# Three orders turned round in a gated linear attention stage, and a value projection one level sooner

**Trace summary.** The page is one execution under the profiler, slowest core; times in us unless marked ns, Lnnn a source line. Parts: engine busy times, 40 slices in busy tenths (PEclk is TensorE's granted clock), DMA queues, the critical chain, the costliest instruction groups (busy, mean ns, idle before and its releaser), DMA issues. The chain is left out here.

```text
span 1353.0 us, 48897 instructions
## 1 busy us (share of the span) xinstructions
PE 1277.9 (94%) x20656; PEld 1038.2 (77%) x20656; DVE 1008.3 (75%) x2129; ACT 823.7 (61%) x1536; POOL 860.8 (64%) x953
## 2 busy tenths in 40 slices
PE   5999999999999999999999988999999999999997
PEld 4787888787787787887887877777777777777775
DVE  4768789788888888887987885787666666666664
ACT  4456666656757557556666555666666666666664
POOL 5455476467457458457557575667777677767775
PEclk9889999999999999999999898999999999999999
DMA  8000000000000000000000000000000000000000
GB/s 238 16 3 4 3 4 3 3 3 4 3 3 3 4 3 4 3 3 3 4 3 3 3 3 1 1 8 8 9 8 9 9 9 8 17 8 9 9 8 16
DMA packets 18105, 15.78 MB, mean 12 GB/s; under 512 B 2800, under 2 KB 15456, under 8 KB 17888
## 3 DMA queue, kind: packets, MB, share of 16 engines
q1 hardware_dynamic: 17888, 12.65, 3.3%
HBM read 8.45 MB, written 4.19 MB: 9 GB/s over the span
## 5 line engine op out<-in xcount | busy, mean ns | idle before, releaser
L1399 POOL TENSOR_TENSOR HGL<-HG,HGH 128x512 fp32r<-128x512 f32 x224 | 289.9, 1298 | 148.1 <-ACT HGH L1335 146.7
L1018 DVE TENSOR_TENSOR Z<-Z,TT 128x512 f32<-128x512 f32 x384 | 284.4, 780 | 72.3 <-PE L L741 54.6
L1435 DVE TENSOR_TENSOR TU<-SG,U 128x512 f32<-128x512 f32 x176 | 120.2, 683 | 125.6 <-PE U L320 65.1
L1379 ACT ACTIVATE SG<-G 128x512 f32<-128x512 f32 x224 | 133.1, 594 | 112.9 <-PE G L320 112.8
L1335 ACT ACTIVATE HGH<-HG 128x512 fp32r<-128x512 f32 x224 | 140.6, 627 | 37.1 <-DVE HG L1439 36.0
L1439 DVE TENSOR_TENSOR HG<-TU,C 128x512 f32<-128x512 f32 x176 | 120.9, 687 | 6.1
L738 PEld LDWEIGHTS L<-Z 64*64 64x64 f32 x6144 | 102.7, 138 | 24.1 <-DVE Z L1018 20.5
L943 POOL TENSOR_TENSOR Z<-Z,AL 128x512 f32<-128x512 f32 x64 | 89.4, 1407 | 49.2 <-ACT AL L836 25.0
L822 ACT ACTIVATE Z<-PJ 128x512 f32<-128x512 f32 x64 | 38.4, 601 | 130.5 <-PE PJ L320 130.5
L738 PE MATMUL L<-Z 64*64 64x32 f32 x6144 | 113.8, 224 | 3.6 <-DVE Z L1018 3.4
L1043 DVE COPY_PREDICATED AC<-MASK,L 128x512 f32<-128x512 uint32 x128 | 109.7, 857 | 0.0
(11 more groups left out here) (191 smaller groups left out, 3214.2 us busy)
## 6 DMA issues: line engine op xcount, KB each, us to landing
out<-X SPq DMA_DIRECT2D x16, 256.0 KB, 2.3
GUR<-in_L_ffn_w_gate SPq DMA_DIRECT2D x1, 704.0 KB, 16.7
GUR<-in_L_ffn_w_up SPq DMA_DIRECT2D x1, 704.0 KB, 6.8
WD<-in_L_ffn_w_down SPq DMA_DIRECT2D x1, 704.0 KB, 4.5
X<-in_L_attn_x SPq DMA_DIRECT2D x2, 256.0 KB, 3.6
Z<-in_L_attn_Wk SPq DMA_DIRECT2D x1, 256.0 KB, 3.0
Z<-in_L_attn_Wa SPq DMA_DIRECT2D x1, 256.0 KB, 3.9
Z<-in_L_attn_Wq SPq DMA_DIRECT2D x1, 256.0 KB, 4.1
```

The costliest lines, as they stand in the source:

```text
L1018: nc.vector.tensor_tensor(z, z, run, ALU.mult).then_inc(s.up, 1)
L1379: nc.scalar.activation(SG[0:rows, n % 2, :], G[n % 2][0:rows, :], ACT.Silu).then_inc(s.silu_done, 1)
L1399: nc.gpsimd.tensor_tensor(HGL[0:rows, n % RING, :], HG[0:rows, n % RING, :], HGH[0:rows, n % RING, :].bitcast(F32), ALU.subtract).then_inc ...
L1435: nc.vector.tensor_tensor(TU[:, n % 2, :], SG[:, n % 2, :], U[n % 2][:, :], ALU.mult).then_inc(s.tu_done, 1)
```

**Timings so far.**

- time, median of 3 runs (lowest, highest): 1348.57 us (1347.86, 1352.82)
- the profiled execution: its time, its span: 1354.74 us, 1353.0 us
- granted TensorE clock, mean: 0.983
- TensorE matmul busy: 1277.9 us (94%)
- VectorE busy: 1008.3 us (75%)
- ScalarE busy: 823.7 us (61%)
- GpSimd busy: 860.8 us (64%)

**Task.**

```python
q, k, v = heads(xn @ Wq), heads(xn @ Wk), heads(xn @ Wv)
alpha = sigmoid(heads(xn @ Wa + ba))
k = k / maximum(norm(k), 1e-12)
def step(S, inp):
    q_t, k_t, v_t, a_t = inp
    S = a_t[..., None] * S + k_t[..., None] * v_t[..., None, :]
    return S, einsum('bhji,bhj->bhi', S, q_t)
out = moveaxis(scan(step, S0, (q, k, v, alpha))) .reshape(B, T, 512) @ Wo + residual
```

**Patch.** Four edits. ScalarE's Square of the keys reads the copied keys in Z instead of the PSUM bank, behind a wait for the copy, and the bank counts as read after the Copy; a semaphore of its own, `k_squared`, tells TensorE of the square. GpSimd makes the key norms of the second half before its gate products. ScalarE places the last level of the second half behind the gates taken beside that level. The fourth projection of values moves from beside level 0 of the second half to level 6 of the first, and VectorE's scaling of it with it.

```diff
-                      (0, 6): [("o", -1, 1), ("v", 0, 2), ("t", 1, 0)],
-                      (1, 0): [("r", 0, 0), ("v", 0, 3), ("r", 0, 1)],
+                      (0, 6): [("o", -1, 1), ("v", 0, 2), ("v", 0, 3), ("t", 1, 0)],
+                      (1, 0): [("r", 0, 0), ("r", 0, 1)],
...
                         elif kind == "s":
-                            pe.wait_ge(s.act_evac, nth_taken["k", g, n])
+                            pe.wait_ge(s.k_squared, g * NP_ + n + 1)
...
                         if kind == "k":
-                            nc.scalar.activation(Z[:, n, K, 0:GT], bank[:, :], ACT.Copy)
-                            last = nc.scalar.activation(KSQ[:, n % 2, :], bank[:, :], ACT.Square)
+                            nc.scalar.activation(Z[:, n, K, 0:GT], bank[:, :], ACT.Copy).then_inc(s.act_evac, 1)
+                            act.wait_ge(s.act_evac, nth_taken[it])
+                            nc.scalar.activation(KSQ[:, n % 2, :], Z[:, n, K, 0:GT], ACT.Square).then_inc(s.k_squared, 1)
+                            return
...
                         if l == NL - 1:
                             place(g, c, BLOCKS)
-                            place(g, c, l)
+                            if c == 0:
+                                place(g, c, l)
                         for it in plan[g, c, l]:
                             if (c, l) == (1, BLOCKS) and it[0] == "a":
                                 spread(g, c)
                             take(it)
                         if (g, c, l) == (NG - 1, 1, BLOCKS):
                             spread(g, c)
+                        if (c, l) == (1, NL - 1):
+                            place(g, c, l)
...
+                        key_norms(g, 1)
                         gate_products(g, 1)
-                        key_norms(g, 1)
                         one_run(g, 2)
                         one_run(g, 3)
...
                         if (c, l) == (1, 0):
-                            scale_values(g, 3)
                             if g == NG - 1:
...
                         elif (c, l) == (0, 6):
                             scale_values(g, 1)
                             scale_values(g, 2)
+                            scale_values(g, 3)
```

More of the change, by code:

```diff
@@ L105, in __init__ @@
         self.guh_ready = sem("guh_ready")
+        self.k_squared = sem("k_squared")
         self.wdh_ready = sem("wdh_ready")
@@ L111, in __init__ @@
                     self.within_done, self.o_done, self.ot_ready, self.normed, self.x1_ready, self.x_new, self.xh2_ready, self.exp_in,
-                    self.exp_done, self.sel_ready, self.guh_ready, self.wdh_ready]
+                    self.exp_done, self.sel_ready, self.guh_ready, self.k_squared, self.wdh_ready]
 class OpeningSems:
```

**After the run.** Change in run time: -1.1%.

The changed kernel took 1335.27 us (median of 4 runs, 1332.27 to 1336.80) against 1350.37 us of the kernel before on the same chip (4 runs, 1347.86 to 1352.82). The ratio is 0.9886, with a 95% interval of 0.9856 to 0.9915: about 15 us less.

What follows compares the result with a forecast made beforehand. TensorE has almost no gaps and VectorE is nearly as full; orders bring 36 us at most. Norms, fourth projection and one bank gap, the rest swallowed by VectorE, give about 1.0 us a group, 16 in all: 1333 us, 8 in 10 within 1322-1345.

Steps and rivals of the forecast that it cites:

- The key norms bring 0.77 us a group: GpSimd's second-half key norms start once their sums are read, so the second projection starts 0.77 us sooner.
- the strongest way to a slower kernel: GpSimd sets the second half, its products a microsecond later per group: about 1364 us; chance of slower 0.05.
- One of the two gaps of 0.39 us is real: Bank freed at ScalarE's Copy saves TensorE two gaps of 0.39 us a group; one of them was counted.
- the gate before the placing brings little: Gate ahead of the last placing copy brings little: VectorE is full behind it, the copy comes later; no term counted.
- The rest is swallowed by VectorE: Of the counted terms, about 1.0 us a group remains; VectorE, nearly as full as TensorE, takes the rest.
- 0.69 less 0.95 plus 0.43 us for the fourth projection: Per group: 0.69 us of scaling leaves VectorE's full stretch for one where it waited, less 0.95, plus 0.43 vanished bank wait.
- the three terms: Per group: 0.77 us for norms, 0.69 less 0.95 plus 0.43 for the fourth projection, one 0.39 us bank gap.

**Why the forecast of the time was right, and its reasons only in part.**

**The total.** Forecast were 1333 us and 16 us less, measured 1335.27 and 15. The attention works off 16 groups of tokens, each in two halves of seven levels; the period is the mean time of a group. It was 49.35 us before and 48.44 after. The cause, by the runs: the norms of the keys made early are the condition, and what pays beside them is that TensorE gets on sooner at three levels of each group. The key projection's bank is free at ScalarE's Copy, which took 0.44 and 0.47 us off the two levels 2, and the gates are taken before the last placing copy, which took 0.53 us off level 0 of the first half. With the norms order and the moved projection only, a group took 49.05 us and the kernel 1340.39; with the bank edit added 48.37 us and 1330.43; with all four 48.44 us and 1335.27. Between 1330 and 1335 us the times alone do not part, and the group periods do by only 0.07 us (0.13 with long and short groups counted alike). So beside the other three the placing edit brought nothing net.

**"The key norms bring 0.77 us a group."** This step failed in its size. Early norms alone brought 0.10 us a group (1344.95 us against 1348.52). They did shorten level 5, by 0.60 us. The forecast asked only when GpSimd's next products are needed and found time enough; it did not ask what they would then run beside. They met VectorE's update of level 6: it took 1.29 us for its two instructions before, 2.70 us with the early norms alone and 3.01 us on the mean in the changed kernel (2.69 and 3.40 in turn), and 0.48 us of the 0.60 was gone. That this is what took the 0.48 us was tried in the changed kernel alone: with GpSimd made to wait for that update, the update was at 1.29 us again, level 6 was 0.53 us shorter, and the kernel took 1327.04 us. Both instructions read two operands in SBUF. The Trainium skill, page "SBUF — State Buffer", section "SBUF: two separate sides", says of a VectorE operation with two SBUF inputs and a GpSimd operation that reads SBUF that the one which starts first has their shared ports for its whole length, while the other stands. The trace agrees: the update grew by 2.70 - 1.29 = 1.41 us, about one of GpSimd's two products (2.52 / 2 = 1.26 us undisturbed).

**"What the orders are worth otherwise."** The early norms are worth far more than that when the other edits are in. With the changed kernel's gate products put back ahead of the norms it took 1383.82 us, 51.81 us a group. TensorE then reaches the first value tile sooner and the norms end later (21.1 to 22.3 us after the group's start, 20.2 to 21.6 before): it stood 0.77 us for scaled values in the group looked at before, 3.11 us in this one; on the mean of ten groups 1.11 and 2.82 us. About the end of such a wait the granted clock fell to 0.50 for 3.4 us or more, in every group. How the loss divides between the longer wait and the slow clock was not taken apart. Bank and placing edits alone, with the projection where it was, did the same (1379.85 us). So the strongest way to a slower kernel, which the forecast saw in GpSimd's late products for the second half, lay in fact in two of the four edits without the norms order. The Trainium skill, page "TensorE: Matmul & The Clock Gate", section "HAM oscillation — how this bites in real kernels", describes this pattern, a wait in each turn of a loop after which every turn starts at the slow clock; the trace agrees, with a half clock in each of the eleven groups.

**"One of the two gaps of 0.39 us is real", "the gate before the placing brings little".** Both terms were too small, at 0.39 and nothing. As the levels themselves show them, they are 0.91 us (two levels 2) and 0.53 us. The argument that VectorE is full there and swallows them was wrong: the levels became shorter by that much, so VectorE did not hold them.

**"The rest is swallowed by VectorE."** A loss came, but from GpSimd's side and in every second group only. In the changed kernel levels 4 to 6 of the first half took 12.82 us in six of eleven groups, the same as with either the bank edit or the placing undone, and there both edits paid: such a group took 47.89 us, 1.16 less than the 49.05 us without the two. In the other five groups these levels took 14.12 us and the group 49.11. There GpSimd's powers ran long: the one of the roots (the inverse square roots of a layer norm, made just ahead of the key norms) 1.99 us and not 1.04, that of the norms 3.38 and not 2.93. The norms ended 17.6 to 18.2 us after the group's start and not at 17.0, and the products for the queries began 0.10 us and not 0.80 us before VectorE's update of level 6, which then took 3.40 us and not 2.69; level 6 took 6.11 us and not 5.41. The long norms' power had begun 0.11 us behind the start of a VectorE update, the short one 0.38 us ahead of it, so again the second to start stood; that is read from the traces, no run moved it alone. With the bank edit or the placing undone, TensorE and VectorE came to these levels later, no group was of the long kind, and for that reason each could be undone at a cost of 0.14 us or less (48.58 and 48.37 us). With some 2.5 us of GpSimd's roots left out, all groups took 47.7 to 48.0 us (mean 47.85), as the short ones do.

**"0.69 less 0.95 plus 0.43 us for the fourth projection."** The forecast was 0.17 us; it brought 49.25 - 49.05 = 0.20 us beside the norms alone and cost 0.10 us beside all others, where its place at level 6 is behind the stretched update.

So the sum, 1.0 us a group, met 0.91 in part by luck: a term too large (the norms) stood beside two too small (bank, placing), and a loss that was allowed for (the three terms add up to 1.33) came from GpSimd and not from VectorE. That the late roots and the stretched update overlap was not taken apart: either removed alone gave 0.56 or 0.59 us a group, both at once was not tried.

**What to carry to other kernels.**

When an operation is moved on an engine beside the path, look up not only when its result is needed but what the other engines do while it runs; a GpSimd product that arrives "early enough" can double the VectorE instruction that it meets, and a wait that delays it can be the cheaper order. Undo every edit of a bundle on its own and try the suspected one alone: here three of four looked worthless when undone and the fourth alone brought a ninth, because undoing either of two edits also undid a collision that had cost as much. Look at the single turns of a loop before the mean over them: 13.41 us was 12.82 and 14.12 in turn, and what showed it was a wait that stood in only five of ten groups. An edit that only brings the engine that sets the time sooner to its next wait can cost many times what it saves, if that wait grows and the clock falls with it.

**What the runs showed of the hardware.**

TensorE's clock stayed at 1.00 through waits of up to 1.0 us in every group of the changed kernel, and through one of 2.1 us in the kernel before; with the norms late it fell to 0.50 about the end of waits of 2.1 to 3.2 us, in each of eleven groups. GpSimd's power over 128x16 took 2.93 us where it began 0.38 us ahead of a VectorE update, and 3.38 us where it began 0.11 us behind the start of one. For one and the same pair of updates the traces have 1.29, 2.69 and 3.40 us: with GpSimd at rest, with its two products begun 0.80 us earlier, and begun 0.10 us earlier.
